# Fewer transposes a block in the last three chunks, a new order of the side jobs, and more identities before the closing transforms

## The edit

- In the last three chunks (`k >= LAST`) a block is turned with six transposes, not seven: the maps `z + 1` and `z + 2`, which landed in column 2 one after the other, are added beforehand by DVE (`second_pair_tile`), one sum a chunk, into a tile that is free or new (`COLS12`).
- The side jobs of image 1 and some of image 0 have new places in `SPREAD`. In particular all eight `conv1` of image 1 lie in the fill at a pace of 2, `norm` at 22, and `emb` and `ek` of image 1 begin at 53 and 64 where they began at 40 and 46. DVE does its part of `conv2`, `conv1` and `emb` four thirds behind TensorE, where it was two, and ScalarE's results for them (`slanted`) have three buffers, not two.
- The bias of the residual is added for both images by one instruction, and the splitting of the cosine matrix is a job of its own.
- At the end of image 1 `busy` does 25 identities ahead of the normalisation, where it did 22, and 3 more between the turning and `cosine_w`.

```diff
--- before.py
+++ after.py
@@ -47,7 +47,8 @@
 P0, P1, P2, P3, P4, P5, PAIR0 = 0, 3, 6, 9, 12, 15, (18, 21)
 DOWN0, UP5 = 24, 27
 COLS01 = 30
-NTILES = 32
+COLS12 = 32
+NTILES = 33
 SLOT = [P0, P1, P2, P3, P4, P5]
 
 SUMS = {"pair0": 0, "z1": 3, "pair2": 6, "z2": 7, "z3": 12, "pair4": 15, "z4": 16, "z5": 21, "z0": 24}
@@ -86,9 +87,9 @@
 
 SPREAD = [
     ("weights", 1, 1, 0, 1), ("bias_2", 1, 1, 1, 1), ("wst", 0, 1, 2, 1), ("conv2", 1, 2, 2, 2), ("bias_1", 1, 1, 5, 1),
-    ("bias_a", 0, 1, 6, 1), ("squares", 1, 1, 7, 1), ("emb", 0, 2, 8, 2), ("conv1", 1, 8, 12, 2.2), ("ek", 0, 2, 16, 4),
-    ("doubled", 1, 1, 30, 1), ("norm", 1, 1, 31, 1), ("inorm", 1, 2, 36, 2), ("wst", 1, 1, 34, 1), ("keys", 1, 2, 40, 3), ("bias_a", 1, 1, 37, 1),
-    ("residual", 0, 1, 36, 1), ("emb", 1, 2, 40, 2), ("ek", 1, 2, 46, 2), ("residual", 1, 1, 60, 1),
+    ("bias_a", 0, 1, 6, 1), ("squares", 1, 1, 8, 1), ("emb", 0, 2, 8, 2), ("conv1", 1, 8, 11, 2), ("ek", 0, 2, 16, 4),
+    ("norm", 1, 1, 22, 1), ("residual", 0, 1, 29, 1), ("doubled", 1, 1, 31, 1), ("inorm", 1, 2, 33, 2), ("keys", 1, 2, 38, 3),
+    ("wst", 1, 1, 47, 1), ("bias_a", 1, 1, 49, 1), ("emb", 1, 2, 53, 3), ("cosine", 0, 1, 61, 1), ("ek", 1, 2, 64, 3),
     ("stats", 0, 6, 91, 1), ("deviation", 0, 1, 98, 1), ("d1", 0, 2, 116, 2), ("d2", 0, 2, 121, 3)]
 X1N, ZN = (103, 107, 108), (108, 110, 113)
 SPLIT_LEAD = 10
@@ -101,7 +102,7 @@
 
 BEHIND_PE = {
     "act": {"conv2": 1, "conv1": 1, "emb": 1, "ek": 1, "zn": 1, "d1": 1},
-    "dve": {"mean": 2, "bias_2": 2, "bias_1": 2, "bias_a": 2, "conv2": 2, "conv1": 2, "emb": 2, "ek": 2, "norm": 2,
+    "dve": {"mean": 2, "bias_2": 2, "bias_1": 2, "bias_a": 2, "conv2": 4, "conv1": 4, "emb": 4, "ek": 2, "norm": 2,
             "inorm": 2, "keys": 1, "split": 1, "d1": 2, "d2": 2},
     "pool": {"mean": 3, "norm": 3, "squares": 1, "deviation": 1}}
 
@@ -125,8 +126,9 @@
         for at, name, b, k in starts:
             at += BEHIND_PE.get(eng, {}).get(name, 0)
             gaps[eng].setdefault(divmod(at, 3), []).append((name, b, k))
-    behind = [("stats", B - 1, t) for t in (1, 0)] + [("busy", B - 1, 22)]
-    behind += stages(B - 1, ("deviation", 1), ("x1n", 3), ("zn", 3), ("d1", 2), ("d2", 2))
+    behind = [("stats", B - 1, t) for t in (1, 0)] + [("busy", B - 1, 25)]
+    behind += stages(B - 1, ("deviation", 1), ("x1n", 3), ("zn", 3))
+    behind += [("busy", B - 1, 3)] + stages(B - 1, ("d1", 2), ("d2", 2))
     return before, gaps, behind
 
 
@@ -147,10 +149,13 @@
     nfour = sum(name in EMPTIES for name, _, _ in before)
     nfour += sum(name in EMPTIES for (s, _), jobs in gaps["pe"].items() if s < FILL for name, _, _ in jobs)
 
+    emptying = {eng: [job for job in before + [job for at in sorted(gaps[eng]) for job in gaps[eng][at]] + behind
+                      if EMPTIES.get(job[0]) == eng] for eng in ("act", "dve")}
+
     def emptied(n):
 
         eng = EMPTIES[plan[n][0]]
-        return eng, sum(EMPTIES[name] == eng for name, _, _ in plan[:n + 1])
+        return eng, emptying[eng].index(plan[n]) + 1
 
     with ExitStack() as ctx:
         def sb(name, shape, dt=F32):
@@ -221,7 +226,7 @@
             xuv = tmp("xuv", [128, Q])
             pairs2 = tmp("pairs2", [128, QUARTER // 2])
             x2 = tmp("x2", [128, REFQ])
-            slanted = tmp("slanted", [128, 2, HALF])
+            slanted = tmp("slanted", [128, 3, HALF])
             mimg = tmp("mimg", [96, BLOCKS * CHUNK + 2])
             wimg = tmp("wimg", [96, L + 2 * (WL + 1)])
             sq = tmp("sq", [96, L + 2 * (WL + 1)])
...
@@ -333,6 +338,10 @@
         def pair_tile(k):
 
             return DOWN0 if k == NG - 1 else COLS01 + k % 2
+
+        def second_pair_tile(k):
+
+            return COLS12 if k == LAST else DOWN0 + NG - k
 
         def wait_copied(eng, m):
 
@@ -835,19 +844,21 @@
                         pe.wait_ge(s_pair, k + 1)
                     else:
                         pe.wait_ge(s_last, 2 + TPC * (k - LAST))
+                        pe.wait_ge(s_lpair, 2 * (k - LAST) + 1)
                         if k == LAST:
                             pe.wait_ge(s_add, sums_done(b, "z4", 1))
                             pe.wait_ge(s_pair, k + 1)
-                        else:
-                            pe.wait_ge(s_lpair, k - LAST)
                 if m >= 2:
                     wait_copied(pe, m - 2)
                 else:
                     pe.wait_ge(s_ex, FILL)
                 z, dr = sums_at(b, i)
                 pair = pair_tile(k)
-                work = [(pair, 0, 0, 0), (pair, 0, 1, -1), (z + 1, dr, 2, -1), (z + 2, dr, 2, 0), (z + 2, dr, 1, 1),
-                        (z + 2, dr, 3, -1), (z, dr, -1, 1)]
+                work = [(pair, 0, 0, 0), (pair, 0, 1, -1), (z + 2, dr, 1, 1), (z + 2, dr, 3, -1), (z, dr, -1, 1)]
+                if k < LAST:
+                    work += [(z + 1, dr, 2, -1), (z + 2, dr, 2, 0)]
+                else:
+                    work += [(second_pair_tile(k), 0, 2, -1)]
                 for at, (tile, dr, col, shift) in enumerate(work):
                     last = nc.tensor.matmul(turned_thirds(zt[:, m % 2, :], n, col), keys_at(tile, r + dr, n, shift),
                                             ident[:, :], start=at == 0, stop=at == len(work) - 1, is_transpose=True,
@@ -961,20 +972,21 @@
                     nc.scalar.dma_start(v2[CR * n:CR * (n + 1), 0:CHUNK],
                                         mimg[64:64 + CR, at:at + CHUNK]).then_inc(s_nin[0], 16)
 
-            def residual(b, _):
-                act.wait_ge(s_xin[b], 16)
+            def residual(_, __):
+                for b in range(B):
+                    act.wait_ge(s_xin[b], 16)
                 act.wait_ge(s_bd6, 1)
-                part = slice(64 + C * b, 64 + C * (b + 1))
-                nc.scalar.activation(v2[part, :], v2[part, :], ACT.Identity, bias=bd6[part, 0:1]).then_inc(s_xres[b], 1)
+                part = slice(64, 64 + C * B)
+                nc.scalar.activation(v2[part, :], v2[part, :], ACT.Identity, bias=bd6[part, 0:1]).then_inc(s_xres, 1)
 
             def slant(name, b, i, rows, which):
 
                 o = group(act, name, b, i)
                 k = convs.index((name, b, i))
                 wait_emptied(act, ("bias_1", "bias_2", "bias_a")[which], b, 0)
-                if k >= 2:
-                    wait_emptied(act, *convs[k - 2])
-                nc.scalar.activation(slanted[0:rows, k % 2, :], o[0:rows, 0:HALF], ACT.Identity,
+                if k >= 3:
+                    wait_emptied(act, *convs[k - 3])
+                nc.scalar.activation(slanted[0:rows, k % 3, :], o[0:rows, 0:HALF], ACT.Identity,
                                      bias=sbias[0:rows, b, which:which + 1],
                                      scale=par[0:rows, P_A1 + which:P_A1 + which + 1]).then_inc(s_slant, 1)
 
@@ -1210,7 +1222,7 @@
                 w = list(dst.shape)[-1]
                 nc.vector.scalar_tensor_tensor(out=dst, in0=o[0:rows, 0:HALF].rearrange("p (h w) -> p h w", w=w),
                                                scalar=bias[0:rows, b, which:which + 1],
-                                               in1=slanted[0:rows, k % 2, :].rearrange("p (h w) -> p h w", w=w),
+                                               in1=slanted[0:rows, k % 3, :].rearrange("p (h w) -> p h w", w=w),
                                                op0=ALU.add, op1=ALU.max).then_inc(s_free["dve"], 1)
 
             def ref_image(b, i):
@@ -1341,6 +1353,8 @@
                 dve.wait_ge(s_add, sums_done(b, "z3", jb))
                 last_total(P4 + jb, -1, P4 + jb, -1, P5 + jb, 0, HL + 1)
                 last_total(P3 + jb, -1, P4 + jb, 0, P3 + jb, -1, HL)
+                dve.wait_ge(s_add, sums_done(b, "z4", 1))
+                last_pair(second_pair_tile(LAST), P3 + 1, -1)
 
             def last_wrapped_sums(name):
 
@@ -1358,6 +1372,7 @@
                 k = NG - 2 if name == "z5" else NG - 1
                 z, dr = sums_at(b, k % NCH)
                 last_pair(pair_tile(k), z, dr)
+                last_pair(second_pair_tile(k), z + 1, dr)
 
             def finish(k, n):
 
@@ -1365,7 +1380,7 @@
                 if n == 0:
                     dve.wait_ge(s_mb, KB * (k + 1))
                     if k % NCH == 0:
-                        dve.wait_ge(s_xres[b], 1)
+                        dve.wait_ge(s_xres, 1)
                 si, sj = n // 2, n % 2
                 rows = ROWS - 1 if si and t == NCH - 1 else ROWS
                 cols = W - sj
...
```

More of the change, by code:

```diff
@@ L280, in program @@
         s_x2 = sems("ref_x")
-        s_xres = sems("x_plus_bias")
+        s_xres = sem("x_plus_bias")
         s_mf = sem("misc_full")
@@ L1404, in cosine_w_low, with cosine_split @@
                                         ALU.subtract).then_inc(s_free["dve"], 1)
[L1406 to L1411, removed]
+            def cosine_split(_, __):
+                dve.wait_ge(s_cos, 16)
+                link(nc.vector.tensor_copy(cosh[:, :], cosm[:, :]))
```

(3 more changed lines are left out.)

## The program it belongs to

```python
def _L0_conv_ref(x, W1, b1, a1, W2, b2, a2, Wa, ba, aa, Wd, bd):      # x: normalised
    embed_w = prelu(conv1x1(x, Wa, ba), aa)
    match_in = prelu(conv1x1(x, W1, b1), a1)
    raw_w = extract_patches(embed_w, 6, 2)
    ref = x.reshape(B, C, H // 2, 2, W // 2, 2).mean(axis=(3, 5))
    ref = prelu(conv1x1(ref, W2, b2), a2)
    w = extract_patches(ref, 3, 1)
    wn = (w / maximum(sqrt(sum(w * w)), 1e-4)).reshape(B, -1, C // 2 * 9)
    xp = extract_patches(match_in, 3, 1).reshape(B, -1, C // 2 * 9)
    yi = softmax(einsum('blc,bqc->blq', wn, xp) * 10.0, axis=1).reshape(B, 576, H, W)
    yt = transposed_conv(yi, raw_w, stride=2)
    return (conv(yt, Wd, stride=2, padding=1) + bd) / 6.0

x = x + _L0_conv_ref(_gn(x), ...)
x = x + einsum('lw,bckw->bckl', Dw, einsum('kh,bchw->bckw', Dh, _gn(x)))
```

## Where the time went without the edit

| | |
|---|---|
| time, median of 3 | 229.48 us (228.99 to 229.79) |
| the profiled execution's own time | 229.59 us |
| its span in the trace | 227.8 us |
| busy: TensorE, weight loads, DVE, ScalarE, GpSimd | 192.6, 160.4, 153.9, 121.0, 101.0 us |
| mean granted TensorE clock | 0.91 of full |
| chain that ended last, by engine | TensorE 52%, DVE 27%, issue 8%, ScalarE 7%, DMA 3% |

### Its profile

One profiled execution on the slowest core, in us unless ns is written; L12 is line 12 of the kernel. 1 busy time (PEld: TensorE's weight loads), 2 busy tenths in 40 slices (PEclk: granted clock), 3 DMA queues, 4 the chain that ended last, 5 costly groups with the idle time before them and its releaser, 6 DMA issues.

```text
span 227.8 us, 3638 instructions
## 1 busy us (share of the span) xinstructions
PE 192.6 (85%) x1242; PEld 160.4 (70%) x1242; DVE 153.9 (68%) x316; ACT 121.0 (53%) x223; POOL 101.0 (44%) x99
## 2 busy tenths in 40 slices
PE   7837967794378995998999799979989899999883
PEld 7714966692257974887778588867867678887781
DVE  4755775666636275799785767787995996646602
ACT  4655346778473675576657767646446343331220
POOL 4064056495565474255997445569439200000000
PEclk9997589589855999999999999999999999999965
DMA  6961388574000078411131000002303100000532
GB/s 168 225 107 41 61 118 142 144 166 90 1 0 0 9 103 124 53 51 54 51 104 56 0 0 0 3 0 53 52 3 103 51 3 0 0 4 0 105 54 52
DMA packets 11410, 13.39 MB, mean 59 GB/s; under 512 B 7760, under 2 KB 8320, under 8 KB 10960
## 3 DMA queue, kind: packets, MB, share of 16 engines
q1 hardware_dynamic: 11024, 12.66, 28.3%
q10 hardware_dynamic: 368, 0.50, 0.6%
HBM read 4.41 MB, written 1.18 MB: 25 GB/s over the span
## 4 chain that ended last, share of the span: by engine, by line
PE 52%; DVE 27%; issue 8%; ACT 7%; DMA 3%; ACTq 1%; SPq 1%; DVEq 0%; POOL 0%; POOLq 0%
PE zt L852 14%; PE yt L868 14%; PE ps L823 13%; DVE negm L1302 6%; DVE mr L1297 4%; PE pm L888 3%; DVE ml L1293 3%; ACT nt L1035 3%; DMA par<-params 2%; DVE bnst L1383 2%; DVE v L1374 2%; DVE ys L1317 2%; PE pm L899 2%; DVE mimg L1211 2%; ACT slanted L977 1%
## 5 line engine op out<-in xcount | busy, mean ns | idle before, releaser
L625 POOL TENSOR_TENSOR nt<-nt 128x599 f32<-128x599 f32 (+1 forms) x46 | 62.4, 1357 | 46.0 <-ACT nt L1052 38.5
L852 PEld LDWEIGHTS zt<-ident,nt 128*125 128x125 f32 (+1 forms) x420 | 53.7, 177 | 14.6 <-issue 2.3
L852 PE MATMUL zt<-ident,nt 128*125 128x128 f32 (+1 forms) x420 | 57.1, 276 | 0.6 <-POOL nt L625 0.6
L868 PE MATMUL yt<-ys,ek 125*128 125x384 f32 (+1 forms) x120 | 49.6, 494 | 3.0 <-DVE ys L1317 3.0
L1052 ACT ACTIVATE nt<-nt,rps 128x599 f32<-128x599 f32 x36 | 28.7, 797 | 23.3 <-DVE rps L1309 23.3
L1035 ACT ACTIVATE nt<-ps,negm 128x576 f32<-128x576 f32 x32 | 23.7, 741 | 27.4 <-DVE negm L1302 27.4
L1302 DVE TENSOR_REDUCE negm<-ps 128x1 f32<-128x576 f32 x32 | 24.1, 755 | 17.3 <-PE ps L823 16.8
L1374 DVE SCALAR_TENSOR_TENSOR v<-yt,v 32x384 f32<-32x384 f32 (+3 forms) x48 | 26.3, 547 | 6.3 <-PE yt L868 4.8
L1045 ACT ACTIVATE ys<-zt 125x384 f32<-125x384 f32 (+1 forms) x34 | 16.5, 486 | 20.3 <-PE zt L852 20.0
L823 PE MATMUL ps<-wh,mh 128*128 128x288 f32 x64 | 18.2, 367 | 7.7 <-ACT nt L1035 7.5
L868 PEld LDWEIGHTS yt<-ys,ek 125*128 125x128 f32 (+1 forms) x120 | 18.5, 190 | 5.3 <-DVE ys L1317 4.3
(11 more groups left out here) (164 smaller groups left out, 295.6 us busy)
## 6 DMA issues: line engine op xcount, KB each, us to landing
nt<-nt SPq DMA_DIRECT2D x12, 285.2 KB, 3.0
xuv<-x SPq DMA_DIRECT2D x8, 281.9 KB, 5.6
vim<-mimg SPq DMA_DIRECT2D x8, 144.0 KB, 4.2
v<-x SPq DMA_DIRECT2D x2, 288.0 KB, 9.3
vim<-mimg SPq DMA_DIRECT2D x8, 72.0 KB, 2.5
x_copy<-v SPq DMA_DIRECT2D x2, 288.0 KB, 2.7
xr<-x_copy SPq DMA_DIRECT2D x4, 144.0 KB, 3.1
out<-res SPq DMA_DIRECT2D x8, 72.0 KB, 2.3
```

The costliest lines, as they stand in the source:

```text
L625: pool.tensor_tensor(nt[:, dst, (to + 1) * KP + 1:(to + 1) * KP + 1 + n], nt[:, one, (row1 + 1) * KP + 1:(row1 + 1) * KP + 1 + n], nt[:, o ...
L852: last = nc.tensor.matmul(turned_thirds(zt[:, m % 2, :], n, col), keys_at(tile, r + dr, n, shift), ident[:, :], start=at == 0, stop=at == ...
L868: nc.tensor.matmul(yt[:, k % 2, 0:CHUNK], ek[b][0:n, blk, :], ys[0:n, blk, :], start=blk == 0, stop=blk == KB - 1).then_inc(s_mb, 1)
```

## On the chip

Change in run time: -0.47%.

The kernel takes 228.43 us (median of 20 runs, 226.18 to 230.13) beside 229.49 us before (20 runs, 228.43 to 231.12): a ratio of 0.9953, 95% interval 0.9933 to 0.9973, so 1.1 us less (0.6 to 1.5). 4.6 us less had been forecast. The profiled execution took 228.47 us with a span of 226.6 us (227.8 before).

What follows compares the result with a forecast made beforehand. TensorE was taken to bound the last three chunks, nearly without a gap from 180 to 207 us. The terms 1.65 - 0.3 + 2.0 + 1.3 gave about 4.6 us less, 224.9 us, in a range of 221.8 to 228.6 us.

Steps and rivals of the forecast that it cites:

- The step on the side jobs: In the fill, DVE's larger lag and the third buffer cut waits of 4.0 and 6.4 us: 1.3 us less.
- The step on the clock: End of image 1: six more identities fill gaps around the turning; if the clock holds, some 2.0 us come back.
- The transposes: Last three chunks: one transpose of 0.11 us fewer in 15 blocks, 1.65 us less, against 0.3 us for DVE's sums.
- TensorE's share: Last three chunks: one transpose of 0.11 us fewer in each of 15 blocks, 1.65 us less.
- DVE's term: Three sums of 0.79 us for the last chunks; only the first, in front of chunk 9, charged, at 0.3 us.
- The other side: DVE's maxima and query splits in the fill, or sums before chunk 9, delayed, clock still falling: 231 us; slower 0.09.

## Review

### Why the prediction was wrong in size

The direction was right, and the size was wrong: 4.6 us less had been forecast and 1.1 us less (0.6 to 1.5) was measured. The main cause of the small gain is one job: the change moved DVE's splitting of the cosine matrix (a conversion and a subtraction) from place 36 to 61, beside tile 22. Put back at 36, with the rest of the change kept, the kernel took 225.18 us where the change takes 228.43, by the ratios to the kernel before (0.9831 and 0.9953) 2.8 us less. That is most of the 3.5 us that were missing.

- **The step on the side jobs: 1.3 us less forecast, 0.7 us more measured.** It looked at the waits of the fill alone (6.4 us of DVE for ScalarE's `slanted`, 4.0 us of TensorE for DVE's `mimg`) and didn't ask where the moved jobs land. Both waits went as said. But the new places alone, with the transposes and identities of before, took 0.7 us more (ratio 1.0031, 0.9999 to 1.0063). At tile 22 DVE spends 0.76 and 1.56 us on the splitting, beside GpSimd's sums; at place 36, with GpSimd idle, the same two instructions take 0.21 and 0.25 us. They stand ahead of a copy that TensorE then waits 1.76 us for and of the tile's maximum. The trace has the change 1.84 us ahead at tile 21 and 0.71 us at tile 23; with the job at 36 the lead grows there from 2.20 to 3.09 us. In the traces the job at 61 costs 2.0 us at this place; the rest of the 2.8 us lies behind the last chunk, where the earlier kernel gets more of its work done ahead of the clock's fall. The job does this harm only in company: moved to 61 in the kernel before, it changed nothing (ratio 1.0006, 0.9976 to 1.0036). There TensorE already stalled 1.55 us at this tile, for a softmax chain behind ScalarE's residual of 2.21 us, and the stall ahead of the copy took the place of that one. The change took the residual away and put the splitting in its place; that reading of the company comes from the traces and was not tested by itself.
- **The step on the clock: 2.0 us less forecast, nothing gained.** The prediction held it only a little likelier than not that the clock would hold, and yet put the full 2.0 us into its sum. Three more identities did fill the 0.68 us gap ahead of the turning, and three more the one behind it, but the first transform's 32 matmuls took 4.91 us, after 4.74. A gap is not needed for the fall: with identities among all the small instructions TensorE was busy through 216 to 217 us and the clock fell there just the same. In all eight profiled executions it fell between 215.6 and 217.8 us from the start of the span, with the program at different points: in the run with identities among the small instructions in the midst of the turning, in the change 0.5 us into the first transform, and, with the cosine job back at 36, as that transform ended, which then took 2.92 us. What sets that moment is open. In all eight it also lies 2.0 to 5.9 us behind the start of the turning, so that the small instructions bring the fall about with some delay is not ruled out; no run puts the turning far from 215 us. The identities were not timed alone. From their start to the end of the span the change takes 19.62 us, after 19.33, and the four traces with 22 identities spread over 19.0 to 19.9 us, so neither a gain nor a cost can be told.
- **The transposes, 1.65 us less 0.3 us for DVE's sums.** TensorE's share was right: a block takes 0.66 us, not 0.77, and with DVE's second sums left out the last chunks are 1.63 us shorter. DVE's term was mis-sized: the three sums of 0.79 us cost 0.82 us, not 0.3. The charge was laid on the first sum only, but DVE's list has no room from 177 to 194 us: the sums delay `xd` and `d1l` of image 0 behind them, and TensorE loses 0.30 and 0.52 us there. Net it is 0.81 us in the trace. Timed alone, the six transposes brought 1.8 us (ratio 0.9921, 0.9897 to 0.9944). Of the 2.5 us in that run's trace 0.82 us lie in the last chunks, 0.31 us behind them, and 1.37 us ahead of them, where nothing of the transposes acts; that part isn't explained.
- **The other side.** The strongest way to a slower kernel was named as DVE's maxima being held up by the new order. That is what happened, in chunk 7 and not in the fill, and it took most of the gain, not all.

The two parts timed alone, 1.8 us less and 0.7 us more, give 1.1 us less together, which is the change. Each of the two has an interval of more than half a microsecond to either side, so the agreement is in part luck, and it leaves room for an effect of the identities of up to about 1 us.

### To carry to other kernels

When a plan moves many jobs, look at each target place for two things: what that engine has to hand over next, and what the engine beside it is doing. DVE's job took 0.46 us where GpSimd was idle and 2.32 us beside GpSimd's sums; ahead of a copy and a maximum it stalled TensorE by 1.76 us, and one such place ate what the other moves had brought. A new sum on an engine that is "off the path" is priced by what stands behind it in its list, not by the one consumer that waits for the sum. A gain that is only a little likelier than not doesn't go into the sum in full. And before paying for filler matmuls, compare traces in which the work stands at different times, and see whether the clock's fall moves with the work.

### What the runs showed of the hardware

- The granted clock fell from 2.4 to 1.2 GHz at 215.6 to 217.8 us from the start of the span in all eight profiled executions, while the turning ahead of it began anywhere from 210.3 to 215.8 us. TensorE was busy without a gap as it fell in the run with identities among the small instructions, and the 23 us of nearly steady work behind the fall, 216.5 to 239.6 us, didn't bring the clock back. The Trainium skill, page "TensorE: Matmul & The Clock Gate", section "The HAM clock gate", describes a gate that drops to half rate when the engine has been idle. The trace of that run, with TensorE busy 1.00 of the microsecond in which the clock fell, doesn't agree.
- A kernel that is earlier at that moment gains more than its lead: with the cosine job at 36 the identities started 2.44 us ahead of the change's (204.54 and 206.98 us), the same 32 matmuls took 2.92 us at full clock, and from the identities to the end of the span it was 17.56 us beside 19.62 us.
- A stall of TensorE can cost twice, but need not: in the profiled execution with the side jobs alone it was busy 2.3 of 4 us, and the next 2 us ran at 1.2 GHz; in three other traces with 2.2 of the same 4 us busy the clock stayed full.
- DVE's conversion and subtraction of 96 columns took 0.76 and 1.56 us beside sums of GpSimd's, and 0.21 and 0.25 us with GpSimd idle.
